# Attention kernel: two of eight groups keep pair sums, and DVE's maximum remainder and inverse sums are formed differently

## The diff under test

```diff
@@ -53,7 +53,7 @@
 UNIT_TAPS = (2, 10, 16)
 GROUPS = TILES[1] // GROUP
 
-DUO_GROUPS = ()
+DUO_GROUPS = (2, 5)
 SLOT = [g + sum(d < g for d in DUO_GROUPS) for g in range(GROUPS)]
 SLOTS = GROUPS + len(DUO_GROUPS)
 SLOT_RING = GROUPS + NCH
@@ -122,19 +122,19 @@
 RINGS0 = [plan_ring0(b) for b in range(B)]
 
 
-PE_STEP1 = ("P1 x x p x x x w x w x x w x S x w A x x w T x x w x x w x x w x x w m x x w x x w x x w x x w x x w "
+PE_STEP1 = ("P1 x x p x x x w x w x x w x S x w A x x w x T x w x x w x x w x x w x m x w x x w x x w x x w x x w "
              "r x x w")
-ACT_STEP1 = "e k e e e e e e e e e e e e e e e e e e e e e y e e e e e e e e r e e"
-DVE_STEP1 = "u u k u u u u u u u u n0 u c u u u n1 u n2 u u n3 u u u u u u u z u y u u f u u u u u"
-
-
-PE_LAST1 = ("P1 x x p x x x w x w x x w x S x w A x x w T x x w x x w x x w x x w m x x w x x w x x w x x w x x w "
+ACT_STEP1 = "e k e e e e e e e e e e e e e e e e e e e e y e e e e e e e e e r e e"
+DVE_STEP1 = "u u k u u u u u u u u n0 u c u u n1 u n2 u n3 u u u u u u u u u z y u u u f u u u u u"
+
+
+PE_LAST1 = ("P1 x x p x x x w x w x x w x S x w A x x w x T x w x x w x x w x x w x m x w x x w x x w x x w x x w "
              "x x w")
-ACT_LAST1 = "e k e e e e e e e e e e e e e e e e e e e e e y e e e e e e e e e e"
+ACT_LAST1 = "e k e e e e e e e e e e e e e e e e e e e e y e e e e e e e e e e e"
 DVE_LAST1 = "k q1 n0 n1 n2 q3 n3 y q5 q7"
 
 
-HELD = {'mix': 6, 'sum': 7, 'attn': 2, 'row': 5}
+HELD = {'mix': 6, 'sum': 8, 'attn': 2, 'row': 5}
 
 
 def plan_ring1():
@@ -261,7 +261,7 @@
         wnum = sb("wnum", [P, CHUNK])
         normed = sb("normed", [P, CHUNK])
         inv_c = sb("inv_c", [P, CHUNK // 32])
-        inv = sb("inv", [P, CHUNK])
+        inv = sb("inv", [C, CHUNK])
         theta = (sums[0:32, :], upper_lower[0:32, 0, :])
         mx = sb("mx", [P, 2, QT, 8])
         mx1 = sb("mx1", [P, 2, QT])
@@ -668,7 +668,7 @@
                 c, kind = RING1[user][1] or (0, None)
                 if kind == "sum":
 
-                    pe.wait_ge(total_taken, b * NCH + c + 1)
+                    pe.wait_ge(u_ready, step_no(b, 1, c) + 1 + 1)
                 elif kind == "attn":
 
                     pe.wait_ge(cam_w_ready, b + 1)
@@ -1454,8 +1454,11 @@
                 v.tensor_reduce(whole, mx[:, par, :, 0:n], AX.X, ALU.max).then_inc(mx_step, 1)
 
                 dve.wait_ge(mx_step, at + 2)
-                v.tensor_tensor(left, mx1[:, par, :], whole if layer else whole.bitcast(F32),
-                                ALU.subtract).then_inc(mx_ready, 1)
+                for lt in range(QT):
+                    tile = whole[:, lt:lt + 1]
+                    last = v.tensor_scalar(left[:, lt:lt + 1], tile if layer else tile.bitcast(F32),
+                                           mx1[:, par, lt:lt + 1], -1.0, ALU.subtract, ALU.mult)
+                last.then_inc(mx_ready, 1)
 
             def add_group(b, g):
 
@@ -1531,14 +1534,14 @@
                     dve.wait_ge(total_taken, at + 1)
 
                     dve.wait_ge(u_ready, step_no(b, 1, c) + 1)
-                    v.transpose(inv[:, :].rearrange("p (a b) -> p a b", b=32),
+                    v.transpose(sum_bank(c).rearrange("p (a b) -> p a b", b=32),
                                 inv_c[:, :].unsqueeze(2).to_broadcast([P, CHUNK // 32, 32])).then_inc(norm1_step, 1)
                 if 3 in stages:
 
                     dve.wait_ge(norm1_step, at + 1)
 
                     dve.wait_ge(num_taken, b * NCH + (c + 1 + 1))
-                    v.tensor_tensor(normed[:, :], wnum[:, :], inv[:, :], ALU.mult).then_inc(u_ready, 1)
+                    v.tensor_tensor(normed[:, :], sum_bank(c), wnum[:, :], ALU.mult).then_inc(u_ready, 1)
 
             def split_y0(b, k):
```

## What the kernel has to compute

```python
# layer 0: 4096 queries, 1024 keys
beta = softmax(einsum('bcs,bct->bst', theta, phi), axis=-1)
o = einsum('bct,bst->bcs', g, beta)
x = gamma * einsum('oc,bchw->bohw', w_o, o) + x
...
# layer 1, position branch: 4096 queries, 4096 keys
p = bn_relu(conv3x3(x, w_pam1))
energy = einsum('nlo,nom->nlm', q, k)
attn = softmax(energy, axis=-1)
p = gamma * einsum('ncm,nlm->ncl', v, attn) + p
p = bn_relu(conv3x3(p, w_pam2))
...
# layer 1, channel branch (64 x 64 attention), then the sum of both through w_out
out = einsum('oc,nchw->nohw', w_out, p + c) + b_out
```

## Where the time went without the edit

| | |
|---|---|
| median of 3 runs | 933.15 us (933.02 to 988.15) |
| time of the profiled execution | 933.29 us |
| its span, slowest core | 931.5 us |
| busy PE / DVE / POOL / ACT | 851.0 / 667.0 / 570.5 / 526.3 us |
| the chain that ended last | PE 50%, POOL 21%, DVE 16%, ACT 7%, issue 5% |
| costliest: ACT probs L1219 | 276.4 us, 598 ns each |
| POOL duos L597 | 282.9 us, 2357 ns each |
| POOL quads and qall L600 | 83.2 and 76.9 us, 1300 and 1374 ns each |

### Profiler output for the unedited kernel

The page is one execution under the profiler, slowest core; times in us unless marked ns, Lnnn a source line. Parts: engine busy times, 40 slices in busy tenths (PEclk is TensorE's granted clock), DMA queues, the critical chain, the costliest instruction groups (busy, mean ns, idle before and its releaser), DMA issues.

```text
span 931.5 us, 15432 instructions; the slowest of 8 cores (929.0 to 931.5 us)
## 1 busy us (share of the span) xinstructions
PE 851.0 (91%) x6068; PEld 380.3 (41%) x6068; DVE 667.0 (72%) x1089; ACT 526.3 (57%) x888; POOL 570.5 (61%) x351
## 2 busy tenths in 40 slices
PE   5899899899989998989989989989999999999997
PEld 2444366343333333324654435644333333332364
DVE  8788456797888788745676965578887878784533
ACT  6366632366666566565646664325666666666633
POOL 8422333389999999983311224335999999999500
PEclk8699999799999999999999999997999999999999
DMA  4000000000000000000100000000000000000001
GB/s 108 0 1 1 1 23 0 1 1 2 2 1 1 14 1 1 1 1 12 23 12 12 1 1 0 1 1 1 1 2 1 1 1 2 1 1 2 1 12 34
DMA packets 3527, 6.63 MB, mean 7 GB/s; under 512 B 1280, under 2 KB 1536, under 8 KB 3456
## 3 DMA queue, kind: packets, MB, share of 16 engines
q1 hardware_dynamic: 3232, 5.61, 2.5%
q10 hardware_dynamic: 224, 0.04, 0.0%
HBM read 3.56 MB, written 2.10 MB: 6 GB/s over the span
## 4 chain that ended last, share of the span: by engine, by line
PE 50%; POOL 21%; DVE 16%; ACT 7%; issue 5%; DMA 0%; POOLq 0%; ACTq 0%; DVEq 0%
PE work L648 24%; POOL duos L597 15%; PE acc L648 15%; PE ring L648 10%; ACT probs L1219 5%; DVE mx L1443 4%; DVE mx L1496 4%; POOL quads L600 3%; DVE mx_cols L1457 2%; POOL qall L600 2%; DVE pooled L1475 1%; DVE inv L1514 1%; PE acc L975 1%; DVE y_pad L1549 1%; DVE keys L1701 1%
## 5 line engine op out<-in xcount | busy, mean ns | idle before, releaser
L1219 ACT ACTIVATE probs<-work 128x512 f32<-128x512 f32 x512 | 276.4, 598 | 174.6 <-PE work L648 88.0
L597 POOL TENSOR_TENSOR duos<-probs 128x1024 f32<-128x1024 f32 x120 | 282.9, 2357 | 56.3 <-ACT probs L1219 34.0
L1443 DVE TENSOR_REDUCE mx<-ring 128x1 f32<-128x512 f32 x360 | 236.3, 682 | 82.2 <-PE ring L648 81.6
L648 PE MATMUL acc<-probs,pt_ct 64*64 64x512 f32 x2048 | 288.6, 607 | 5.0 <-ACT probs L1219 0.6
L648 PE MATMUL work<-x_in,keys 64*64 64x512 bf16 x1024 | 172.7, 390 | 23.1 <-ACT probs L1219 21.4
L648 PE MATMUL ring<-keys,x_in 64*64 64x512 bf16 (+1 forms) x656 | 131.3, 400 | 6.3 <-DVE mx L1443 3.1
L1443 DVE TENSOR_REDUCE mx<-work 128x1 f32<-128x512 f32 x152 | 103.5, 681 | 21.9 <-PE work L648 21.7
L648 PEld LDWEIGHTS work<-x_in,keys 64*64 64x64 bf16 x1024 | 55.5, 107 | 150.8 <-ACT probs L1219 79.8
L648 PEld LDWEIGHTS acc<-probs,pt_ct 64*64 64x64 f32 x2048 | 78.6, 133 | 47.5 <-ACT probs L1219 35.1
L623 POOL TENSOR_TENSOR x_in<-part,coarse 64x512 bf16<-64x512 f32 x32 | 43.9, 1371 | 75.2 <-ACT coarse L1133 74.3
L1496 DVE TENSOR_REDUCE mx<-ring 128x1 f32<-128x512 f32 x116 | 76.2, 686 | 19.2 <-PE ring L648 18.4
(11 more groups left out here) (173 smaller groups left out, 1027.5 us busy)
## 6 DMA issues: line engine op xcount, KB each, us to landing
x_in<-in_x SPq DMA_DIRECT2D x8, 256.0 KB, 4.0
out<-quads SPq DMA_DIRECT2D x16, 128.0 KB, 2.4
pc<-in_w_c SPq DMA_DIRECT2D x1, 576.0 KB, 5.1
pc<-in_w_c2p SPq DMA_DIRECT2D x1, 288.0 KB, 5.6
pc<-in_w_c2c SPq DMA_DIRECT2D x1, 288.0 KB, 6.4
idn<-in_ident SPq DMA_DIRECT2D x1, 64.0 KB, 5.5
wi<-in_w_in ACTq DMA_DIRECT2D x1, 32.0 KB, 3.9
proj_v<-in_w_v SPq DMA_DIRECT2D x2, 16.0 KB, 3.7
```

Of the source, the lines that this page charges most:

```text
L597: nc.gpsimd.tensor_tensor(duos[:, :, :], *halves, ALU.add).then_inc(duo_ready, 1)
L648: return nc.tensor.matmul(o, a, r, start=start, stop=stop)
L1219: nc.scalar.activation(probs[:, t % 8, :], score_bank(c, t), ACT.Exp).then_inc(exp_done, 1)
L1443: v.tensor_reduce(mx[:, par, lt, kc:kc + 1], bank, AX.X, ALU.max).then_inc(max_done, 1)
```

## Expected

POOL was taken to bound the second attention's steps, and PE after the change. 933 - 19 (full steps) - 1 (last steps) - 3 (first attention) = 910, put at 912 us for new waits, range 901 to 925.

## Measured

New time over old: 0.9732, so faster.

The changed kernel takes 908.22 us (907.38 to 908.5), the kernel before 933.38 us: ratio 0.9732, 95% interval 0.972 to 0.9744, which is 25 us or 2.7% faster. One of the four runs of the kernel before, at 988.15 us, was a slow one, and the ratio leaves such runs out. The forecast was 912 us with 901 to 925, so the time lies in the range; two of the reasons behind it do not hold and its main term is mis-sized, as the experiments show.

What follows compares the result with a forecast made beforehand.

Steps and rivals of the forecast that it cites:

- POOL as the limit of the second attention: Second attention steps: POOL sets the pace, with 29.0 us of work in a 31 us step, against 28.6 on PE.
- Worth of the relief: Second attention: two dropped POOL sums make PE the limit, a step 29.6 us; 1.4 us for each of 14 steps, about 19.
- end steps: Two last steps of the second attention: a quad sum less on both engines, some 1 us together.
- The remainder of the maximum in the second attention: DVE step in the second attention: leaves DVE off the limit and only eases waits; no separate gain in the sum.
- The remainder in the first attention: DVE step on the first attention's chain: 1.24 us, four single columns may take 0.4; 3 us gained for both images.
- The inverse sums in PSUM: Final product on DVE in the second attention, 0.84 us: leaves DVE off the limit and only eases waits.
- The way to a slower kernel that the prediction named: Sum holds its bank until the product is done, two remain for maxima; step 31.5 us, about 940; slower by over 2%: 0.03.

## Looking back

### Why the prediction was right in the time, and wrong in two of its reasons

The main cause of the 25 us: POOL set the pace of the second attention, and two dropped sums took it off the limit, but this pays only because DVE's remainder of the maximum no longer pairs two SBUF tensors. With all eight groups summed down to 128x512 (quads) again and the rest as in the changed kernel, it takes 921.6 us in place of 908.2; with the remainder put back as one step over two SBUF tensors it takes 945.8. The DVE steps and the new order without the duos take the kernel before from 933.0 to 921.6 us.

**POOL as the limit of the second attention: right.** With all groups summed to quads and everything else as in the changed kernel, a step takes 31.00 us, of which POOL works 29.02; with two groups left as duos a step takes 30.29 us. With four groups left as 128x1024 sums (duos) in place of two POOL loses another 2.5 us in a step and the kernel stays at 907.3 us, so with two POOL is no longer the limit. That PE then is, as was foreseen, is read from its 28.6 us of work in a step of 30.3 and from its 79% of the chain that ended last; its idle time ends for two thirds with ACT's exponentials and for one third with DVE's reductions.

**Worth of the relief, 1.4 us for each of 14 steps, 19 us: mis-sized for a step, near in the sum by luck.** The new step was put at 29.6 us and is 30.29; the old one is 31.33 and not 31.0. A step gives 1.04 us with the whole change, and only 0.71 of them (31.00 to 30.29) come with the duos. The second attention still gives 21.6 us against 19 + 1, since its first step and its last two gave about 2 us each (the last, for one, went from 29.2 to 27.4 us, read between the last two additions of numerators, `wnum`, of the first image). PE's work was put at 28.6 us and 0.24 to 0.48 more for two slots; it is 28.59 us, and 1.7 us go without work, where 0.6 were allowed for. A step gain put too high, and end steps and a first attention put too low, made up for each other: this is why 912 us came so close to 908.2.

**The remainder of the maximum in the second attention, said to be off the limit and to "only ease waits": wrong, and this is the step that carries the result.** With the remainder put back as one step over four columns, and nothing else changed, the kernel takes 945.8 us in place of 908.2. The duos without the rewritten DVE steps and the new order make the kernel before slower, 951.8 against 933.0 us, though a step's POOL work falls to 26.8 us. The prediction took each part of the change for a term to be added. Alone, the duos cost 19 us and the rest saves 11; together they save 25. The reason: a DVE step with two SBUF inputs is held while an instruction of POOL runs, up to 2.35 us for a duo. While POOL set the pace, its instructions ran end to end and the remainder mostly fell late into one of them and took about 1.02 us. With POOL relieved, its duos wait for ACT, and in the full steps of both kernels that keep the one-step remainder one of them starts 0.02 to 0.07 us ahead of it, so nearly the whole of 2.35 us is waited for. DVE comes late, PE runs out of banks (with the duos alone it stands still for 1.59 us), and in most steps, seven and eight of ten, the granted clock then falls to about half for some 3 us. With the duos alone, where the product of numerator and inverse sums is held as well, a step takes 32.6 us with the clock at 1.00 and 34.1 us where it falls; with the remainder alone as one step the hold adds 1.66 us and the clock another 1.48 (31.95 us for a step that kept its clock, 33.43 for one that did not). That it is the pairing is shown by single columns written as pairs, which make it 956.3 us, while single columns with a scalar never take over 0.219 us.

**The remainder in the first attention, 3 us: right in kind, low in size.** The prediction read 1.24 us for 128x4 elements as waiting for POOL, which it was: free, the same step takes 0.17 us. The parts ahead of the second attention gave 3.5 and 2.0 us; with the one step put back, the weighing starts at 183.2 us again and no longer at 179.7, and the 2.0 us of the second image are lost too (211.5 us between the two attentions, 208.8 in the kernel after, 210.8 before).

**The inverse sums in PSUM, said to ease waits: nothing.** With them back in SBUF the kernel takes 907.1 us, since in the new order the product starts ahead of POOL's duo and is not held. The way to a slower kernel that the prediction named, the sum's bank held longer, did not come about in any size that matters: a step takes 30.29 us with the bank held and 30.20 without. The strongest way to a slower kernel was another one: the hold that grows when POOL is relieved.

**What stays open.** The new order of the steps (`PE_STEP1`, `ACT_STEP1`, `DVE_STEP1`) was not tried alone, so its share in the 11 us that the parts without duos give is not known; nor was it tried whether another place of the remainder in DVE's order would do as well as the scalar form.

### What to carry to other kernels

When an engine that set the pace is relieved, its instructions move against those of its neighbours, and a wait between two engines that was short by position can become as long as the longest instruction: look ahead for every DVE step over two SBUF tensors, however small, before the load on POOL is changed. A tiny step that can be written on single columns with one tensor and a per-partition scalar was never held here, at 0.207 us in place of 0.149. And parts of a change are not added up until it has been asked whether one of them is what allows the other.

### What the runs showed of the hardware

- A DVE instruction over two SBUF tensors of 128x1 took 0.149 us free and up to 2.344 us beside a 128x1024 addition on POOL; over 128x4 it took 2.32 us and ended within 0.04 us of POOL's. The one that starts first is not slowed: where DVE's product over two SBUF tensors came first it took 0.67 us and POOL's duo 2.58 in place of 2.35; where the duo came first the product took 1.62.
- The same work with a tensor and a per-partition scalar, 128x1 in bf16 or f32, took 0.202 to 0.219 us in all 128 cases of the kernel after, also beside a running duo. The Trainium skill, SBUF — State Buffer, section Who interferes with whom, counts `tensor_scalar` among the operations that can contend, if it enters a mode with two ports; by that, single columns here entered none.
- A pause of PE brings the clock down often, but not always. With the duos alone PE worked 2.40 us of the 4 between 304 and 308 us, and the clock was at 0.50 in the next two. With the remainder put back as one step it worked 2.41 us of the 4 between 301 and 305 us, and the clock stayed at 1.00; in the neighbouring steps it fell. In the kernel after, with 3.46 us of work in the 4 around the same place of the step, it stayed:

```profile
318.00:322.00 4.00, 3.46 (x46) 1.64 (x39) 3.89 (x10) 2.57 (x5) 2.54 (x2) 1.00 0.00 0
```

- Ten or twelve slots in the product with ones cost PE no busy time over eight that the windows show: 28.59 and 28.61 us in a step, against 28.70 with eight.
